# Conv, attention and expert block on 8 cores: a last norm from accumulated row sums, one PSUM bank per norm tile, and new orders

## The chip, the cores and the metric

The kernel runs on the 8 cores of one Trainium2 chip. Every core computes one sequence of the batch by itself; nothing is exchanged. The time is that of the slowest core, in microseconds, the median of several runs.

## What is computed

Each core has one sequence `x` of 750 tokens with 128 features. Three blocks follow each other; all activations stay on the core.

```python
# block 1: bottleneck convolution, two norms, pooling
h = silu(conv1d(xt, w_compress, b_compress))            # 128 -> 64
h = silu(conv1d(h, w_main, b_main, padding=1))          # 64 -> 64, 3 taps
h = conv1d(h, w_expand, b_expand)                       # 64 -> 128
y = layer_norm(h + x, g_conv_norm, b_conv_norm)
y = layer_norm(gelu(y @ w_ff1.T + b_ff1) @ w_ff2.T + b_ff2 + y, g_ff_norm, b_ff_norm)
h = maxpool(y, window=3, stride=1)                      # 748 tokens
# block 2: linear attention with decay, 8 heads of 16, on the norm of h
h = h + rmsnorm(attention(layer_norm(h))) * norm_scale
# block 3: experts, on the norm of h ("the last norm")
f = layer_norm(h) * g + b
h = h + shared(f) + sum over 2 of 8 experts of weight_e * (swiglu(f @ in.T) @ out_e.T)
```

The attention keeps a running state: per head a cumulative sum of log decays over the tokens, and a cumulative sum of k times v, both carried from the first half of the sequence to the second.

## The kernel before

The 750 tokens are cut in two chunks, `c` = 0 (384 tokens) and `c` = 1 (366), each of three tiles of up to 128 tokens. Chunk `c` owns four of the eight PSUM banks (`bank(c, n)`). Every engine has its own program. For each engine a generator `steps(c)` yields at the named steps `STEPS` (compress, conv, ln1, y, ff1, ln2, z, pool, ln3, hn, v, qk, ktm, cum, the attention's s0 to t2, at, out, res, f, gate, h0 to h3, shared, cnt, e0 to e5), and `walk` runs the two chunks' generators in the order of a string in `ORDERS` with the letters 0, 1 and w (a piece of the split weights). So those strings set which chunk's step stands when in each engine's queue; semaphores make a consumer wait for its producer, one set for each chunk. DMA queues matter only at the start (loads) and the end (stores).

`FILLS` gives, by chunk and step, how many multiplications without use TensorE runs ahead of that step: `keep_busy` multiplies a constant tile of 256 columns into a bank that is free there (`FREE_BANK`).

A norm of the front part (ln1, ln2, ln3; `residual`, `projected`, `square`, `normalise`) works so: TensorE multiplies by a centring matrix (the mean goes out in the matmul), the three tiles stand side by side in one bank (`j * NC1`), ScalarE squares each tile and accumulates the row sums in `var`, GpSimd (POOL) raises `var` to -0.5 (`rstd`), VectorE multiplies (`ntm`), TensorE transposes back, and another engine evacuates (`y`, `z`, `n3`).

The last norm (steps res and f): VectorE scales the attention's output (`o_scaled`, `o2`), adds it to `held` (the tokens' residual) with the factor `rrms` that POOL made of ScalarE's squares (`ss`), then takes `bn_stats` and `bn_aggr` of each tile, makes `f_ve`, POOL makes `f_rstd`, VectorE subtracts and multiplies (`ntf`, in the trace f_normed), TensorE transposes (L391), ScalarE adds scale and bias (`f`). The masks of the attention (L993) and the states (L1000, L1003) of chunk 1 are done by VectorE in the same stretch.

In the expert part an expert unit (e0 to e5: half the experts for one tile) is six products of 512 columns (L683 to L685); even units are summed by VectorE (L1119), odd ones by ScalarE (L826) and POOL. Routing takes an exponential of ScalarE, which needs another table of functions than silu.

Of the kernel before, what the change touches and what calls it, by code (L numbers as in the profile page):

```python
# [17 lines left out]
ALU = mybir.AluOpType  # L18
# [4 lines left out]
POOL = 3  # L23
OUT_LEN = SEQ - POOL + 1
TILE = 128
# [28 lines left out]

WCOLS = {}


def _layout():
# [34 lines left out]
    PE="00w101010010100100010100100010110001010100111110010011001101000111101101110110111",  # L93
    ACT="00101001010100010010001100100101010100101111001001110001010010111110110111010111",
    DVE="010ww0010w101010ww0w00w1011000w010ww010111000w001110100111110001100100110111110110011100111",
    POOL="0001101000000ww01w1110100w1101w00ww0000111101110001w101011010100010111100011110010110111",
# [9 lines left out]
FREE_BANK = dict(compress=2, conv=1, ln1=0, y=0, ff1=1, ln2=3, z=0, pool=0, ln3=1, hn=2, v=3, qk=3, ktm=1, cum=2, s0=3,  # L106
# [9 lines left out]
    "f_steps pe_f f_ready f_high f_low pe_gate route route_exp "  # L116
# [9 lines left out]
def build(nc, wpack, wsplit, brow, bexp, x, out):  # L126
    with ExitStack() as ctx:
# [12 lines left out]
        def vec(name, p0=0, p1=D):  # L140
# [29 lines left out]
        cum = both("cum", [D, TILES, HEADS])  # L170
        ktm = both("k_tm", [D, TILES, D])
# [9 lines left out]
        f_st, f_mv = both("f_stats", [D, TILES, 6]), both("f_mv", [D, TILES, 2])  # L181
# [114 lines left out]
        def _(pool):  # L296
# [63 lines left out]
        def _(pe):  # L360
# [23 lines left out]
            def steps(c):  # L384
# [14 lines left out]
                def residual(src, at, b):  # L399
# [5 lines left out]
                def projected(src, name, b):  # L405
# [821 lines left out]
```

## Time and profile before

| | |
|---|---|
| time, median of 3 runs | 103.97 us (103.74 to 104.11) |
| time of the profiled execution | 104.12 us |
| its span on the slowest core (core 6) | 102.3 us |
| spans of the 8 cores | 101.3 to 102.3 us |
| busy: PE, DVE, ACT, POOL | 96.6, 62.4, 46.1, 35.9 us |
| mean granted TensorE clock, core 6 | 1.000 |

PE is TensorE, DVE VectorE, ACT ScalarE, POOL GpSimd. All rows are of the slowest core, times in us from the start of its span. Matmul ends are modelled, and matmuls overlap; the distance from one start to the next is what a matmul costs. A single precision product is two records.

### The profile page before, as it was taken

Reading aid. Unit: us, or ns where it says so; the run is one execution under the profiler, and the core shown is the slowest. Engines: PE = TensorE matmul, PEld = TensorE weight load, DVE = VectorE, ACT = ScalarE, POOL = GpSimd, SP = SyncE. Lnnn points to the kernel's source line nnn. Section 1 sums busy time; section 2 is a strip of 40 time slices with the busy share of each in tenths; the row PEclk is TensorE's granted clock in tenths of the full one; section 3 lists DMA queues with packets and bytes.
Section 4 is the critical chain, followed back from the end, with each engine's and each line's share of the span. In section 5 each row is a group of like instructions: output and inputs, shape, how many; then the busy total and the mean of one; then the engine's idle time right before and its main releaser. Section 6 shows DMA issues by size and latency. Waiting matters only on the chain.

```text
span 102.3 us, 1894 instructions; the slowest of 8 cores (101.3 to 102.3 us)
## 1 busy us (share of the span) xinstructions
PE 96.6 (94%) x688; PEld 79.2 (77%) x688; DVE 62.4 (61%) x202; ACT 46.1 (45%) x137; POOL 35.9 (35%) x60
## 2 busy tenths in 40 slices
PE   4999999999999999999999989999999999999960
PEld 4944779889859656787548979999899889888850
DVE  4603268690379878686596944994664697408281
ACT  5033579138774343572311049255079656133600
POOL 4700301404970077003023030333303297407780
PEclk9999999999999999999999999999999999999999
DMA  2989920000000000000000000000000000000011
GB/s 18 276 196 263 317 91 6 0 0 0 0 6 6 0 0 0 0 0 6 0 0 0 0 6 0 0 0 0 0 3 0 6 3 26 26 0 0 0 51 48
DMA packets 1750, 3.47 MB, mean 34 GB/s; under 512 B 205, under 2 KB 1483, under 8 KB 1613
## 3 DMA queue, kind: packets, MB, share of 16 engines
q1 hardware_dynamic: 1597, 3.25, 11.9%
q10 hardware_dynamic: 144, 0.11, 0.4%
q8 instruction: 5, 0.08, 0.4%
q14 instruction: 4, 0.03, 0.1%
HBM read 2.97 MB, written 0.38 MB: 33 GB/s over the span
## 4 chain that ended last, share of the span: by engine, by line
PE 88%; DVE 6%; ACT 1%; issue 1%; DVEq 0%
PE PS L367 17%; PE PS L540 7%; PE PS L683 5%; PE PS L685 5%; PE PS L684 5%; PE PS L402 4%; PE PS L561 3%; PE PS L634 3%; PE PS L635 3%; PE PS L639 3%; PE PS L391 3%; PE PS L653 3%; PE PS L580 2%; PE PS L424 2%; PE PS L408 2%; PE PS L555 2%
## 5 line engine op out<-in xcount | busy, mean ns | idle before, releaser
L367 PE MATMUL PS<-busy 128*128 128x256 f32 x145 | 24.5, 307 | 1.5 <-DVE busy L839 1.5
L367 PEld LDWEIGHTS PS<-busy 128*128 128x128 f32 x145 | 20.5, 203 | 2.2 <-DVE busy L839 1.5
L327 POOL TENSOR_TENSOR rstd<-var,weights 128x3 f32<-128x3 f32 x6 | 5.2, 866 | 23.0 <-ACT squares L706 23.0
L318 POOL TENSOR_TENSOR w_lo<-split_staged,w_hi 128x384 fp32r<-128x384 f32 x8 | 8.1, 1022 | 6.3 <-DVE w_hi L914 6.3
L826 ACT ACTIVATE scores<-PS,comb 128x128 f32<-128x128 f32 x20 | 5.7, 368 | 9.2 <-PE PS L685 9.2
L683 PE MATMUL PS<-w_hi,h_hi 128*128 128x512 f32 (+1 forms) x26 | 9.9, 379 | 0.0
L684 PE MATMUL PS<-w_lo,h_hi 128*128 128x512 f32 (+1 forms) x26 | 9.8, 377 | 0.0
L685 PE MATMUL PS<-w_hi,h_lo 128*128 128x512 f32 (+1 forms) x26 | 9.8, 377 | 0.0
L993 DVE TENSOR_TENSOR scores<-PS,weights 128x512 f32<-128x512 f32 x12 | 7.7, 686 | 2.0 <-PE PS L540 1.9
L1119 DVE SCALAR_TENSOR_TENSOR held<-PS,comb,held 128x128 f32<-128x128 f32 x12 | 4.1, 345 | 7.0 <-PE PS L685 6.9
L540 PE MATMUL PS<-q_own,k 64*128 64x512 f32 x24 | 7.6, 641 | 0.0
L926 DVE TENSOR_TENSOR normed<-PS,rstd 128x384 f32<-128x384 f32 x6 | 3.3, 554 | 5.3 <-POOL rstd L327 5.3
L706 ACT ACTIVATE squares<-PS 128x130 f32<-128x130 f32 x18 | 4.8, 275 | 3.3 <-PE PS L480 3.0
L347 POOL TENSOR_TENSOR scores<-scores 128x256 f32<-128x256 f32 x5 | 3.7, 735 | 5.6 <-ACT scores L826 5.6
L685 PEld LDWEIGHTS PS<-w_hi,h_lo 128*128 128x128 f32 x26 | 4.9, 188 | 1.0
L684 PEld LDWEIGHTS PS<-w_lo,h_hi 128*128 128x128 f32 x26 | 4.9, 188 | 0.8
L683 PEld LDWEIGHTS PS<-w_hi,h_hi 128*128 128x128 f32 x26 | 4.9, 188 | 0.8
L634 PE MATMUL PS<-f_hi,w_hi 128*128 128x384 f32 x16 | 5.5, 342 | 0.0
L635 PE MATMUL PS<-f_hi,w_lo 128*128 128x384 f32 x16 | 5.4, 336 | 0.0
L774 ACT ACTIVATE num<-PS 128x256 f32<-128x256 f32 x6 | 2.3, 380 | 5.1 <-PE PS L561 5.1
L337 POOL TENSOR_TENSOR f_lo<-f,f_hi 128x384 fp32r<-128x384 f32 x2 | 2.0, 1002 | 7.1 <-DVE f_hi L1062 7.1
L341 POOL TENSOR_TENSOR h_lo<-q_exp,h_hi 128x384 fp32r<-128x384 f32 x2 | 2.0, 1008 | 6.4 <-ACT h_hi L802 6.4
(203 smaller groups left out, 225.3 us busy)
## 6 DMA issues: line engine op xcount, KB each, us to landing
split_staged<-wsplit SPq DMA_DIRECT2D x1, 1536.0 KB, 11.0
weights<-wpack SPq DMA_DIRECT2D x1, 705.0 KB, 7.9
out<-held SPq DMA_DIRECT2D x4, 64.0 KB
x<-x_cm SPq DMA_DIRECT2D x1, 192.5 KB, 3.4
x<-x_cm SPq DMA_DIRECT2D x1, 183.5 KB, 4.3
weights<-wpack SPq DMA_DIRECT2D x1, 161.0 KB, 3.3
weights<-wpack ACTq DMA_DIRECT2D x1, 104.0 KB, 3.6
out<-held SPq DMA_DIRECT2D x1, 63.0 KB
```

The costliest lines, as they stand in the source:

```text
L318: TT(w_lo[:, cols], staged[:, cols], w_hi[:, cols].bitcast(F32), ALU.subtract).then_inc(w_low, 1)
L327: TT(rstd[c][:, :], var[c][:, :], w("halfneg"), ALU.pow).then_inc(s["rstd_ready"], 1)
L367: mm(PS[:, CB * c + FREE_BANK[name], 0:BUSY], busy[:, 0:D], busy[:, :], start=True, stop=True)
L540: mm(PS[:, B + 2 + r, :].rearrange("p (a n) -> p a n", a=GH), k[c][rows, tile(j)], q_own[c][rows, :, tile(j)], start=True, stop=True, tile ...
L634: mm(dst, part(name, 0, lo, hi), f_hi[c][:, :], start=True, stop=False)
L635: mm(dst, part(name, 1, lo, hi), f_hi[c][:, :], start=False, stop=False)
L683: mm(dst, hi, part("expert_out", 0, *cols), start=hh == 0, stop=False)
L684: mm(dst, hi, part("expert_out", 1, *cols), start=False, stop=False)
L685: last = mm(dst, lo, part("expert_out", 0, *cols), start=False, stop=hh == 1)
L706: last = A(junk[c][:, j, 0:width], bank(c, (2, 1, 3)[n], j * width, (j + 1) * width), ACT.Square, scale=D ** -0.5, accum_out=var[c][:, j:j ...
L826: last = A(prod[c][k % 2][:, e, :], bank(c, 1, e * D, (e + 1) * D), ACT.Identity, scale=comb[c][:, j, 1, e:e + 1])
L993: V.tensor_tensor(sm[c][j % 2][:, b, :, :], src, causal, ALU.mult).then_inc(s["masked"], 1)
```

## The change

The last norm no longer takes `bn_stats`: each residual add accumulates its row sum (`accum_out`), VectorE makes a shift of it, and ScalarE squares the shifted tile and accumulates, straight into `f_ve`. In the front part each norm tile has a bank of its own and its own signal, ScalarE squares a tile as soon as it is there, and other intermediates move to bank 0. h is transposed a step later. For chunk 1 the log decays of chunk 0 are summed by POOL (`logl_sum`) and enter with one product; chunk 0's last state is added to chunk 1's first by VectorE, no longer multiplied in for each tile. In chunk 1 the exponential of the routing and what follows from it move behind the four hidden steps. All four order strings and the fill table are new, and the call that issues the fills named "pool" is gone.

```diff
+F_SCALE = ((1.0 + EPS) / D) ** 0.5
...
-    DVE="010ww0010w101010ww0w00w1011000w010ww010111000w001110100111110001100100110111110110011100111",
+    DVE="ww10000w011w01w001w1001100w001000ww00w110110000w1100101101001111100010100111111110110100111",
...
 FILLS = [
-    dict(compress=14, y=9, ln2=3, z=3, pool=2, ln3=2, hn=14, v=3, ktm=6, cum=2, s0=1, f=24, gate=4, h0=1, cnt=3, e0=1),
-    dict(y=18, ln2=1, pool=5, cum=1, out=4, f=11, gate=6, h0=1, e5=6),
+    dict(compress=13, conv=1, y=8, ff1=1, z=5, pool=26, hn=1, v=2, ktm=1, cum=5, s0=2, out=3, f=3, e1=1, e2=3),
+    dict(y=13, ff1=1, z=13, pool=29, ln3=2, hn=4, out=3, gate=2, h0=1, h1=1, e5=1),
 ]
...
+                    if name == "ktm" and c == 0:
+
+                        pool.wait_ge(s["log_ready"], 1)
+                        last_rows = rows_of(0, TILES - 1)
+                        TT(logl_sum[:, :], logl[0][:, 0, :], logl[0][:, 1, :], ALU.add).then_inc(logl_summed, 1)
+                        pool.wait_ge(logl_summed, 1)
+                        TT(logl_sum[0:last_rows, :], logl_sum[0:last_rows, :], logl[0][0:last_rows, TILES - 1, :],
+                           ALU.add).then_inc(logl_summed, 1)
...
-                        mm(PS[:, B + b, j * NC1:(j + 1) * NC1], src[:, at + j * TILE:at + (j + 1) * TILE], w("center"),
-                           start=j == 0, stop=False, skip_group_check=True)
...
+                        mm(PS[:, B + 1 + j, 0:NC1], src[:, at + j * TILE:at + (j + 1) * TILE], w("center"), start=True,
+                           stop=False)
...
-                        last = mm(PS[:, B + b, j * NC1:(j + 1) * NC1], src[:, tile(j)], W[0:HALF + 1, lo:hi],
-                                  start=False, stop=j == TILES - 1, skip_group_check=True)
-                    last.then_inc(s["pe_ln"], 1)
+                        mm(PS[:, B + 1 + j, 0:NC1], src[:, tile(j)], W[0:HALF + 1, lo:hi], start=False,
+                           stop=True).then_inc(s["pe_ln"], 1)
...
                 yield "z"
-                keep_busy(c, "pool")
-                pe.wait_ge(b_split, 8)
-                bias("eps", 3)
                 yield "pool"
                 keep_busy(c, "ln3")
...
-                to_tm(h[c], 0, "pe_htm")
                 yield "ln3"
                 keep_busy(c, "hn")
 
+                to_tm(h[c], 0, "pe_htm")
                 pe.wait_ge(s["norm_ready"], 3)
...
+                    pe.wait_ge(logl_summed, 2)
+                    mm(place, w("ones"), logl_sum[:, :].unsqueeze(1).broadcast_to([D, TILES, HEADS]), start=True,
+                       stop=False, skip_group_check=True)
...
-                    if c:
-                        pe.wait_ge(S["state_ready"][0], state_steps(TILES - 1))
+                    if c and j == 0:
+                        pe.wait_ge(S["state_ready"][0], state_steps(0, TILES - 1))
                         mm(place, q[c][:, tile(j)], state[TILES - 1][:, :], start=first, stop=False, skip_group_check=True)
...
                 def square(n, width):
-                    act.wait_ge(s["pe_ln"], n + 1)
                     for j in range(TILES):
-                        last = A(junk[c][:, j, 0:width], bank(c, (2, 1, 3)[n], j * width, (j + 1) * width), ACT.Square,
+                        act.wait_ge(s["pe_ln"], TILES * n + j + 1)
+                        last = A(junk[c][:, j, 0:width], bank(c, 1 + j, 0, width), ACT.Square,
                                  scale=D ** -0.5, accum_out=var[c][:, j:j + 1])
...
                 yield "out"
+                for j in range(TILES):
+                    act.wait_ge(s["f_shifted"], 1 if j < TILES - 1 else 2)
+                    last = A(junk[c][:, j, 0:D], held[c][:, j, :], ACT.Square, bias=f_shift[c][:, j:j + 1], scale=F_SCALE,
+                             accum_out=f_ve[c][:, j:j + 1])
+                last.then_inc(s["var_ready"], 1)
                 yield "res"
...
+                if c:
+                    exponentials()
                 yield "shared"
...
-                for j in range(TILES):
-                    V.scalar_tensor_tensor(held[c][:, j, :], o2[c][:, j, :], rrms[c][:, j:j + 1], held[c][:, j, :],
-                                           ALU.mult, ALU.add).then_inc(s["f_steps"], 1)
-                for j in range(TILES):
-                    dve.wait_ge(s["f_steps"], j + 1)
-                    V.bn_stats(f_st[c][:, j, :], held[c][:, j, :]).then_inc(s["f_steps"], 1)
...
+                steps_of = [slice(0, TILES - 1), slice(TILES - 1, TILES)]
+                for tiles in steps_of:
+                    for j in range(TILES)[tiles]:
+                        V.scalar_tensor_tensor(held[c][:, j, :], o2[c][:, j, :], rrms[c][:, j:j + 1], held[c][:, j, :],
+                                               ALU.mult, ALU.add,
+                                               accum_out=f_sum[c][:, j:j + 1]).then_inc(s["f_steps"], 1)
+                    dve.wait_ge(s["f_steps"], tiles.stop)
+                    V.tensor_scalar(f_shift[c][:, tiles], f_sum[c][:, tiles], -F_SCALE / D, EPS * D ** -0.5, ALU.mult,
+                                    ALU.add).then_inc(s["f_shifted"], 1)
+                V.tensor_scalar(f_mean[c][:, :], f_sum[c][:, :], 1.0 / D, None, ALU.mult).then_inc(s["f_shifted"], 1)
                 yield "res"
```

What the strings do to the queues is seen in the instructions' order. On VectorE, from the values `vd` of chunk 1 to the masks of its third tile (scores are the masks of chunk 1, o_scaled to f_normed the last norm of chunk 0), before:

```order
L979 TENSOR_TENSOR vd<-PS,vd 128x24x16
L993 TENSOR_TENSOR scores<-PS,weights 128x512 x4
L1024 TENSOR_TENSOR o_scaled<-PS,weights 128x384
L1000 TENSOR_TENSOR state<-PS,weights 128x136
L1031 SCALAR_TENSOR_TENSOR held<-o_scaled,rrms,held 128x128 x3
L1035 BN_STATS f_stats<-held 128x6 x3
L1038 BN_AGGR f_mv<-f_stats 128x2 x3
L1042 TENSOR_SCALAR f_ve<-f_mv 128x3
L1047 TENSOR_SCALAR f_normed<-held,f_mv,f_rstd 128x128 x3
L993 TENSOR_TENSOR scores<-PS,weights 128x512 x2
```

and with the change:

```order
L1002 TENSOR_TENSOR vd<-PS,vd 128x24x16
L1016 TENSOR_TENSOR scores<-PS,weights 128x512 x2
L1049 TENSOR_TENSOR o_scaled<-PS,weights 128x384
L1058 SCALAR_TENSOR_TENSOR held,f_sum<-o_scaled,rrms,held 128x128 x2
L1062 TENSOR_SCALAR f_shift<-f_sum 128x2
L1058 SCALAR_TENSOR_TENSOR held,f_sum<-o_scaled,rrms,held 128x128
L1062 TENSOR_SCALAR f_shift<-f_sum 128x1
L1064 TENSOR_SCALAR f_mean<-f_sum 128x3
L1016 TENSOR_TENSOR scores<-PS,weights 128x512 x2
L1069 TENSOR_SCALAR f_normed<-held,f_mean,f_rstd 128x128 x3
```

Two of the four masks now stand behind the residual adds of chunk 0, and the state product stands behind f_normed.

On TensorE, from the attention output of chunk 1's second tile (L561, the products of scores and vd) to the gate of chunk 0 (L615), before:

```order
L561 MATMUL PS<-scores,vd 32x128 x8
L572 MATMUL PS<-state,q 128x136
L580 MATMUL PS<-weights,num 128x68 x2
L367 MATMUL PS<-busy 128x256 x24
L391 MATMUL PS<-weights,f_normed 128x128 x3
L367 MATMUL PS<-busy 128x256 x4
L414 MATMUL PS<-brow_r,ones 128x30
L615 MATMUL PS<-weights,f 128x10 x3
```

and with the change, from its first tile (L573) on:

```order
L573 MATMUL PS<-scores,vd 32x128 x8
L552 MATMUL PS<-q_own,k 128x512 x2
L379 MATMUL PS<-busy 128x256 x3
L403 MATMUL PS<-weights,f_normed 128x128 x3
L567 MATMUL PS<-vd,k_tm 128x136
L573 MATMUL PS<-scores,vd 32x128 x8
L425 MATMUL PS<-brow_r,ones 128x30
L627 MATMUL PS<-weights,f 128x10 x3
```

The transposes of f_normed stand ahead of chunk 1's second tile instead of behind it, with 3 fills ahead of them for 24.

On ScalarE, from the last norm's `f` of chunk 1 to its silus, before:

```order
L788 ACTIVATE f<-PS,weights 128x384
L792 ACT_TABLE_LOAD
L792 ACTIVATE rt_1<-rt_1 128x24
L793 ACT_TABLE_LOAD
L799 ACTIVATE max_1<-PS 128x384
L799 ACTIVATE n_1<-PS 128x384
```

and with the change:

```order
L805 ACTIVATE f<-PS,weights 128x384
L820 ACTIVATE max_1<-PS 128x384
L820 ACTIVATE n_1<-PS 128x384
L823 ACTIVATE h_hi<-q_exp 128x384
L820 ACTIVATE max_1<-PS 128x384
L823 ACTIVATE h_hi<-k_exp 128x384
L829 ACTIVATE counts<-rt_1 128x3x8 x2
L820 ACTIVATE n_1<-PS 128x384
L810 ACT_TABLE_LOAD
L810 ACTIVATE rt_1<-rt_1 128x24
L837 ACTIVATE counts_cm<-PS 128x384
```

One of the two table loads is gone, the other and the exponential stand behind the four silus and ahead of the copy counts_cm.

## Rows read from the trace of the kernel before

**Rows 1.** The page: span, and busy time of each engine.

```profile
span 102.3 us, 1894 instructions; the slowest of 8 cores (101.3 to 102.3 us)
...
PE 96.6 (94%) x688; PEld 79.2 (77%) x688; DVE 62.4 (61%) x202; ACT 46.1 (45%) x137; POOL 35.9 (35%) x60
```

**Rows 2.** The page: the chain that ended last, by engine.

```profile
PE 88%; DVE 6%; ACT 1%; issue 1%; DVEq 0%
```

**Rows 3.** The page, costliest groups: count, busy us, mean ns, idle before.

```profile
L367 PE MATMUL PS<-busy 128*128 128x256 f32 x145 | 24.5, 307 | 1.5 <-DVE busy L839 1.5
```

**Rows 4.** Timeline, all engines, 49 to 59 us: start, duration, what, [idle before].

```profile
50.12 0.28 ACT L782 ACTIVATE squares<-PS 128x130 f32<-128x130 f32 x1 [1.61 <-PE PS L600]
...
51.09 0.85 POOL L331 TENSOR_TENSOR rrms<-ss,weights 128x3 f32<-128x3 f32 x1 [4.00 <-ACT squares L782]
51.17 1.29 DVE L993 TENSOR_TENSOR scores<-PS,weights 128x512 f32<-128x512 f32 x2 [0.81 <-PE PS L540]
...
52.38 0.55 DVE L1024 TENSOR_TENSOR o_scaled<-PS,weights 128x384 f32<-128x384 f32 x1
...
53.31 0.87 DVE L1031 SCALAR_TENSOR_TENSOR held<-o_scaled,rrms,held 128x128 f32<-128x128 f32 x3
...
55.02 0.17 DVE L1042 TENSOR_SCALAR f_ve<-f_mv 128x3 f32<-128x3 f32 x1
...
55.27 0.85 POOL L334 TENSOR_TENSOR f_rstd<-f_ve,weights 128x3 f32<-128x3 f32 x1 [3.33 <-DVE f_ve L1042]
55.27 3.12 PE L367 MATMUL PS<-busy 128*128 128x256 f32 x24
56.15 0.86 DVE L1047 TENSOR_SCALAR f_normed<-held,f_mv,f_rstd 128x128 f32<-128x128 f32 x3 [0.96 <-POOL f_rstd L334]
...
58.23 0.49 PE L391 MATMUL PS<-weights,f_normed 128*128 128x128 f32 x3
```

**Rows 5.** Timeline of PE over the whole span.

```profile
1.52 3.36 PE L367 MATMUL PS<-busy 128*128 128x256 f32 x14 [1.52 <-DVE busy L839]
...
40.33 0.45 PE L414 MATMUL PS<-brow_r,ones 128*128 128x408 f32 x1
...
46.15 0.79 PE L527 MATMUL PS<-logl,weights 128*128 128x24 f32 x6
46.79 0.38 PE L525 MATMUL PS<-logl,weights 128*128 128x24 f32 x2
```

**Rows 6.** Timeline, all engines, 71 to 78 us.

```profile
73.85 0.86 DVE L1047 TENSOR_SCALAR f_normed<-held,f_mv,f_rstd 128x128 f32<-128x128 f32 x3 [0.97 <-POOL f_rstd L334]
...
74.16 1.47 PE L367 MATMUL PS<-busy 128*128 128x256 f32 x11
...
75.47 0.49 PE L391 MATMUL PS<-weights,f_normed 128*128 128x128 f32 x3
...
76.69 1.28 ACT L792 ACT_TABLE_LOAD   x1
```

**Rows 7.** Timeline, all engines, 22 to 28 us.

```profile
23.38 0.28 ACT L706 ACTIVATE squares<-PS 128x130 f32<-128x130 f32 x1 [1.41 <-PE PS L480]
...
24.19 0.20 ACT L706 ACTIVATION_READ_ACCUMULATOR squares<-PS 128x1 f32 x1
...
24.47 0.85 POOL L327 TENSOR_TENSOR rstd<-var,weights 128x3 f32<-128x3 f32 x1 [5.30 <-ACT squares L706]
...
26.55 0.49 ACT L743 ACTIVATE n<-PS 128x384 f32<-128x384 f32 x1 [0.48 <-PE PS L391]
```

**Rows 8.** Timeline of PE, 84 to 103 us.

```profile
88.18 0.40 PE L683 MATMUL PS<-w_hi,h_hi 128*128 128x512 f32 x1
...
89.58 0.40 PE L683 MATMUL PS<-w_hi,h_hi 128*128 128x512 f32 x1
```

**Rows 9.** Timeline of DVE over the whole span.

```profile
96.78 0.35 DVE L1119 SCALAR_TENSOR_TENSOR held<-PS,comb,held 128x128 f32<-128x128 f32 x1 [2.04 <-PE PS L685]
```

**Rows 10.** Busy time by stretch: PE, PEld, DVE, ACT, POOL; granted clock, DMA.

```profile
20.00:30.00 10.00, 9.69 (x70) 7.97 (x68) 5.33 (x13) 5.98 (x21) 5.24 (x6) 1.00 0.00 1
```

More of the change, by code:

```diff
@@ L432, in steps @@
                 pe.wait_ge(pads, PADS)
-                residual(xs[c], c, 2)
+                if c:
+                    pe.wait_ge(folded, 1)
+                    pe.wait_ge(padded, 7)
+                residual(xs[c], c)
                 pe.wait_ge(s["h1_ready"], 2 - c)
                 for p, a, b in token_halves(n_front):
-                    mm(PS[p:p + HALF, B + 1, 0:b - a], w("conv01"), h1[c][:, a:b], start=True, stop=False)
+                    mm(PS[p:p + HALF, B, 0:b - a], w("conv01"), h1[c][:, a:b], start=True, stop=False)
                 for p, a, b in token_halves(n_front):
-                    last = mm(PS[p:p + HALF, B + 1, 0:b - a], w("conv2", p0=HALF), h1[c][HALF:D, a + 1:b + 1], start=False,
+                    last = mm(PS[p:p + HALF, B, 0:b - a], w("conv2", p0=HALF), h1[c][HALF:D, a + 1:b + 1], start=False,
                               stop=True)
@@ L459, in steps @@
                 last.then_inc(s["pe_ff1"], 1)
-                residual(y[c], 0, 1)
+                residual(y[c], 0)
                 yield "ff1"
@@ L518, in steps @@
                 if c:
-                    pe.wait_ge(S["log_ready"][0], 1)
-                earlier = [(0, j, 0) for j in range(TILES)] if c else []
-                earlier += [(c, j, j + 1) for j in range(TILES - 1)]
-                for n, (of, j, first) in enumerate(earlier):
-                    if (of, j) == (c, 0):
-                        pe.wait_ge(s["log_ready"], 1)
-                        mm(place, w("tri"), logl[c][:, :, :], start=n == 0, stop=False, skip_group_check=True)
-                    rows = rows_of(of, j)
-                    last = mm(place[:, first:TILES, :], w("ones", p1=rows),
-                              logl[of][0:rows, j, :].unsqueeze(1).broadcast_to([rows, TILES - first, HEADS]),
-                              start=(of, j) == (0, 0) and c == 1, stop=(of, j) == (c, TILES - 2), skip_group_check=True)
+                    pe.wait_ge(logl_summed, 2)
+                    mm(place, w("ones"), logl_sum[:, :].unsqueeze(1).broadcast_to([D, TILES, HEADS]), start=True,
+                       stop=False, skip_group_check=True)
+                pe.wait_ge(s["log_ready"], 1)
+                mm(place, w("tri"), logl[c][:, :, :], start=c == 0, stop=False, skip_group_check=True)
+                for j in range(TILES - 1):
+                    last = mm(place[:, j + 1:TILES, :], w("ones"),
+                              logl[c][:, j, :].unsqueeze(1).broadcast_to([TILE, TILES - 1 - j, HEADS]),
+                              start=False, stop=j == TILES - 2, skip_group_check=True)
                 last.then_inc(s["pe_cum"], 1)
@@ L718, in steps @@
                 for p, a, b in token_halves(n_front):
-                    last = A(h2[c][0:HALF, a:b], PS[p:p + HALF, CB * c + 1, 0:b - a], ACT.Silu, bias=vec("main", p, p + HALF))
+                    last = A(h2[c][0:HALF, a:b], PS[p:p + HALF, CB * c, 0:b - a], ACT.Silu, bias=vec("main", p, p + HALF))
                 last.then_inc(s["h2_ready"], 1)
@@ L736, in steps @@
                 square(2, NC1)
-                act.wait_ge(s["pe_htm"], 1)
-                A(held[c][:, :, :], tiled(bank(c, 0, 0, WIDE)), ACT.Identity).then_inc(s["held_ready"], 1)
                 if c == 0:
@@ L741, in steps @@
                 yield "ln3"
+                act.wait_ge(s["pe_htm"], 1)
+                A(held[c][:, :, :], tiled(bank(c, 0, 0, WIDE)), ACT.Identity).then_inc(s["held_ready"], 1)
                 act.wait_ge(s["pe_y"], 3)
@@ L811, in steps @@
                     yield f"h{u}"
+                if c:
+                    exponentials()
                 yield "shared"
```

103 lines of the change are left out of this document (59 added, 44 removed).

## The prediction, made before the changed kernel ran

> **What bounds the kernel now.** I read the page first: span, busy shares, chain. PE is busy 96.6 of 102.3 us [rows 1], and the chain that ended last lies on PE for 88% [rows 2]. That looks like a kernel bound by matmuls. It is not: one group of PE, the fill multiplications of L367, has 145 instructions that compute nothing [rows 3]. Behind the start a fill takes about 0.12 us from start to start (24 in 2.96 us, 55.27 to 58.23, [rows 4]), at the start 0.24 us (14 in 3.36 us, [rows 5]). They stand where PE would wait, so the chain runs through them and hides the latency they cover. The question at each stage is: when is the data ready that the next real matmul wants, and is PE still filling then?
>
> So next I read the timeline where the fills are many. Last norm of chunk 0 [rows 4]: the squares behind the output projection start at 50.12, rrms is done at 51.94, but VectorE does two masks of chunk 1 first (51.17 to 52.46), then o_scaled, a state product, and only at 53.31 the residual adds; statistics end at 55.19, POOL's power takes 55.27 to 56.12, the normalised tiles are done at 57.01. PE, with 24 fills, transposes at 58.23: 1.2 us too late. Chunk 1 is alike [rows 6]: tiles done at 74.71, 11 fills, transposes at 75.47. In the third norm of the front part [rows 7] the squares end at 24.39 and the power at 25.32.
>
> **The change part by part.** The sum follows milestones: at each, PE or the engine it waits for is given its new time by adding durations of rows along the new order, from the milestone before. The number at a part's head is how much earlier than before the kernel then stands at its end.
>
> *Fills.* The table still adds to 145, but the change drops the call that issues the ones named "pool" (26 and 29), so 90 are issued. 55 fills at 0.12 us are 6.6 us of PE time. It is not a gain by itself; PE can now be at the next matmul when its data is.
>
> *Front part, three norms of chunk 0: -0.65 us.* With a bank and a signal for each tile, the squares of tiles 0 and 1 run while PE does the rest. In [rows 7] the squares begin behind all three tiles and take 1.0 us (23.38 to 24.39, of which only the last row stands there); with tiles arriving some 0.25 us apart all but about 0.5 us is hidden, -0.4 us a norm where nothing else is in the way. In the first norm ScalarE's conv input of chunk 1 is ahead, so it gives some 0.3, with one cold fill less about 0.1 more. In the second that is lost: ScalarE first does chunk 1's squares. It comes back there (fewer fills, earlier tiles), and h_0 is ready 0.3 to 0.4 earlier. In the third POOL has chunk 1's power just in front, so that the power of chunk 0 starts at about 23.65 against 24.47. The moved transposition of h puts its copy ahead of n_0 (+0.15). n_0 starts at about 25.9 against 26.55. The three row multiplications of 130 columns in place of one of 390 cost PE less than 0.1 us, while it would wait.
>
> *Attention of chunk 0, front of chunk 1: -1.5.* q, k and their copies move with n_0 (-0.65). Chunk 1's pooling and the first matmul of its third norm now stand ahead of chunk 0's cumulation, not between its score products, and 8 fills stand between the q and k products and the cumulation where 13 stood: the decay weights of chunk 0 are there some 1.1 us earlier. vd_0 is done at 33.1; VectorE turns to chunk 1's norm tiles (to 33.85), then to four masks of 0.64 us each as their scores come (to 36.5). PE waits a little for the second of them, starts chunk 0's first state product at 35.75, then two score products (1.05), and its second attention step at 37.8, since chunk 1's norm tiles are turned earlier and not in between. That step takes 1.0 us, and the bias of chunk 1's V starts at some 38.8 against 40.33 [rows 5].
>
> *Cumulation of chunk 1: -1.5.* Three "ones" products of chunk 0's rows (6 records, 0.79 us busy) become one, as the two records of 0.38 behind them [rows 5]: 0.4 us less, since POOL has summed the rows; two small POOL adds (no row has their size; each between nothing and the 0.85 us of a 128x3 power [rows 7], and I take 0.4) lie in a stretch where POOL has no power to do; full price would still end 8 us before chunk 1's cumulation. The last two states of chunk 0 are no longer multiplied in separately (two products, 0.2 to 0.25 us each); an add of 0.3 us on VectorE replaces them, behind which nobody waits for now. But ScalarE copies at_cm ahead of the decay exponential, which gives 0.4 back on the mask side. at_0 follows chunk 0's last state, which moves by 1.4. The squares of the output projection start at 48.65 against 50.12: still -1.5.
>
> *Last norm of chunk 0: -3.85 at the transposes.* VectorE now has o_scaled ahead of the second mask pair: mask pair to 49.8, o_scaled to 50.35, rrms at 50.5, adds from 50.55. Then the new statistics: two adds, a shift, the third add, a shift, a mean (an add 0.29 in the row of three, the small ones 0.17 each as f_ve), and three squares on ScalarE, which end 1.9 us after the first add starts. The old ones took 53.31 to 55.19, also 1.9. So the edit that names the change is worth nothing in length; it frees VectorE of 0.4 us. POOL's power starts at 52.6 against 55.27, f_normed is done at 54.35 against 57.01 (-2.65), since the masks of tile 1 now end at 53.3. With 3 fills in place of 24 PE is there at 54.4: another -1.2. What is late next: PE stands idle some 1.3 us at 51.4, waiting for those masks, with no fill. Unknown here is what an accumulating add on VectorE costs. No row shows one; the nearest is ScalarE's accumulator read of 0.20 us [rows 7]. From 0 to 0.2 us an add, so 0 to 0.6 on the chain; I take 0.1.
>
> *Last norm of chunk 1: -4.2 at the first expert product, -3.65 at the transposes.* Gate, hidden layer and attention's rest move as they are, VectorE's masks delaying f_hi a little; the cover of 3 fills ahead of the shared bias goes. The first expert product starts at 67.15 by this account, 4.2 earlier. One more expert unit now stands ahead of chunk 1's transposes, in place of 11 fills: 1.40 us a unit (88.18 to 89.58, [rows 8]) against 1.3. f_normed of chunk 1 is done at 71.1, PE transposes at 71.8 against 75.47.
>
> *Rest: -4.8.* From chunk 1's transposes on there is one expert unit less (-1.40), three fills less in front of the last units, and about 0.3 us of waits for the hidden products more. ScalarE's exponential and its table load move behind the four silus; the two loads of 1.28 us that stand in the way of the first silu ([rows 6] has one) leave it. Their new cover is thin: counts_cm is done at 81.1, PE wants it at 81.55. The unit before the last ends at 91.9; VectorE's first product of it starts at 91.95 against 96.78 [rows 9]. The tail behind it is unchanged (adds, four dependent products, store).
>
> Sum: 104.12 - 4.8 = 99.3; that run was 0.15 above the median, so 99.15, and with the accumulating adds 99.3 us again.
>
> The Trainium skill (ScalarE: Activation LUTs, What ACT_TABLE_LOAD costs) charges a drain of 1.38 us on top of 1.28 for each switch. The trace shows none: chunk 1's load at 76.69 takes 1.28 us and the exponential follows [rows 6]. By the page counts_cm would be 0.9 us late for PE and the time 100.2.
>
> **The rivals.**
> *The clock falls (slower end).* At the start a fill of 256 columns takes 0.24 us, the pace of the 1.2 GHz level; afterwards 0.12, that of 2.4 GHz. So a stretch at the lower level costs PE as much again as the work it holds: at the start 14 x 0.12 = 1.7 us for the fills [rows 5], with the first real products an estimated 2.4. Before, PE hardly idles behind the start: 9.69 us busy of the 10 from 20 to 30 [rows 10]. In my account the new kernel idles 0.6 us at 15.7, 0.6 at 48.5 and 1.3 at 51.4, with 55 fills fewer. One fall like the start's: 99.3 + 2.4 = 101.7. Two make 104.1, the time of before; it decides against the change from there on, and a third would make it 106.5. For: no row shows a gap of 1.3 us. Against: 32 fills stay between the front's norms (13, 5, 1, 13), and from 20 to 30, with some waits in it, the granted clock is 1.00 (2.4 GHz) [rows 10].
> The Trainium skill (TensorE: Matmul & The Clock Gate, HAM oscillation) says that a PE that sits waiting between bursts goes back to half clock; by it this mechanism is real; no run here shows yet which gap is enough.
>
> *Orders meet later than by my account.* If the moved masks, or f_hi behind them, are late, the gain of the last norm halves: PE idles at 51.4 for 1.3 us for nothing, and only the overfill of 1.2 and the front's 1.5 stay. 104.1 - 2.7 = 101.4. For: VectorE is the engine with most queued there. Against: VectorE is 61% busy over the span [rows 1] and loses 0.4 us of work here.
>
> *The change does not do what it says.* If the time were PE's real work, removing fills would gain all of 6.6 us: 97.5. Against it stand my idle pieces of some 5 us in sum.
>
> *Fills hidden anyway.* If latencies set everything and my overfill of 1.2 and 0.75 is wrong, only -1.0 from front and cumulation: 103.0.
>
> **How the numbers follow.** Forecast (98.2 to 100.5) 0.55; larger gain, down to 97.3, 0.12; halved gain or one fall (100.5 to 102.5) 0.20; hidden anyway 0.05; two or more falls or a queue that blocks: 0.08, of it 0.03 within 0.3% (about what a measurement tells from no change) and 0.05 slower. Range 97.5 to 101.8 leaves out about 0.2. Faster 0.92, same 0.03, slower 0.05.
>
> **What would show it.** The page should have 90 fills, PE some 7 us less busy, its share at about 91%, the chain with more VectorE and ScalarE. Timeline: n_0 at 25.9, output squares near 48.7, f_rstd of chunk 0 near 52.6, transposes near 54.4 and 71.8, first VectorE product of the last but one unit at 92. Fills of 0.24 us or a granted clock under 1 behind 7 us would show the fall. Wrong would be the whole if the residual adds still started behind both mask pairs, or if an accumulating add took far over 0.35 us.

## The result, and the profile after

The changed kernel takes 101.12 us (median; lowest 100.97) against 103.97 in the same runs: ratio 0.9717, 95% interval 0.9697 to 0.9736. (One more execution of it, 107.32 with one core at 105.5 and all clocks at full, counts in the median and is left out of the ratio.) The forecast was 99.3, range 97.5 to 101.8: faster, as forecast, but 1.8 us short of the likeliest value. The profiled execution took 100.97.

The page, answering to [rows 1 to 3]:

```profile
span 99.2 us, 1791 instructions; the slowest of 8 cores (98.2 to 99.2 us)
...
PE 91.4 (92%) x629; PEld 72.7 (73%) x629; DVE 60.3 (61%) x201; ACT 47.2 (48%) x148; POOL 36.3 (37%) x62
...
PE 82%; ACT 9%; DVE 4%; issue 2%; POOL 1%; DVEq 0%; ACTq 0%
...
L379 PE MATMUL PS<-busy 128*128 128x256 f32 x90 | 18.1, 326 | 1.5 <-DVE busy L862 1.5
```

90 fills are issued, as forecast, and PE is busy 5.2 us less (some 7 were forecast), but the span shrank by only 3.1. Of the chain ScalarE has 9% for 1%, as forecast; VectorE has 4% for 6%, where more was forecast. The last norm of chunk 0 in the timeline (start, duration, what, [idle before]), answering to [rows 4]:

```profile
46.52 0.56 DVE L1044 TENSOR_TENSOR at<-PS,rden 128x384 f32<-128x384 f32 x1
46.84 1.13 PE L552 MATMUL PS<-q_own,k 64*128 64x512 f32 x4
47.90 0.55 PE L604 MATMUL PS<-weights,at 128*128 128x128 f32 x3
48.48 0.49 ACT L790 ACTIVATE at_cm<-PS 128x384 f32<-128x384 f32 x1 [2.68 <-PE PS L604]
48.87 0.23 ACT L778 ACTIVATE vd<-cum 128x24 f32<-128x24 f32 x1
49.03 0.94 PE L612 MATMUL PS<-weights,at_cm 128*128 128x128 f32 x6
49.61 1.28 DVE L1016 TENSOR_TENSOR scores<-PS,weights 128x512 f32<-128x512 f32 x2
50.00 0.28 ACT L794 ACTIVATE squares<-PS 128x130 f32<-128x130 f32 x1 [0.89 <-PE PS L612]
50.44 1.63 PE L552 MATMUL PS<-q_own,k 64*128 64x512 f32 x4 [0.48 <-DVE scores L1016]
50.97 0.85 POOL L343 TENSOR_TENSOR rrms<-ss,weights 128x3 f32<-128x3 f32 x1 [2.55 <-ACT squares L794]
51.93 0.35 DVE L1058 SCALAR_TENSOR_TENSOR held<-o_scaled,rrms,held 128x128 f32<-128x128 f32 x1 [0.45 <-POOL rrms L343]
52.21 0.08 DVE L1058 DVE_READ_ACCUMULATOR held<-o_scaled,rrms,held 128x1 f32 x1
52.80 0.40 ACT L800 ACTIVATE squares<-held,f_shift 128x128 f32<-128x128 f32 x1 [1.91 <-DVE f_shift L1062]
53.20 1.28 DVE L1016 TENSOR_TENSOR scores<-PS,weights 128x512 f32<-128x512 f32 x2
53.88 0.19 ACT L800 ACTIVATION_READ_ACCUMULATOR squares<-held,f_shift 128x1 f32 x1
54.03 1.63 PE L552 MATMUL PS<-q_own,k 64*128 64x512 f32 x4 [0.96 <-DVE scores L1016]
54.14 0.85 POOL L346 TENSOR_TENSOR f_rstd<-f_ve,weights 128x3 f32<-128x3 f32 x1 [2.32 <-ACT squares L800]
55.10 0.86 DVE L1069 TENSOR_SCALAR f_normed<-held,f_mean,f_rstd 128x128 f32<-128x128 f32 x3 [0.61 <-POOL f_rstd L346]
55.59 0.63 PE L379 MATMUL PS<-busy 128*128 128x256 f32 x3
56.06 0.50 PE L403 MATMUL PS<-weights,f_normed 128*128 128x128 f32 x3
```

The adds stand ahead of the second mask pair and wait for rrms alone; PE reaches the transposes 0.1 us after f_normed, no longer 1.2. The milestones of the prediction, each in the slowest core of its run:

| start of | before | after | moved | forecast |
|---|---|---|---|---|
| copy of n_0 | 26.55 | 26.49 | -0.06 | -0.65 |
| V bias, chunk 1 | 40.33 | 40.07 | -0.26 | -1.5 |
| squares of the output projection | 50.12 | 50.00 | -0.12 | -1.5 |
| f_rstd, chunk 0 | 55.27 | 54.14 | -1.13 | -2.65 |
| transposes of f_normed, chunk 0 | 58.23 | 56.06 | -2.17 | -3.85 |
| first expert product | 71.36 | 68.99 | -2.37 | -4.2 |
| transposes of f_normed, chunk 1 | 75.47 | 73.71 | -1.76 | -3.65 |
| first product of the last unit but one | 96.78 | 93.95 | -2.83 | -4.8 |

The cores of one run differ by up to 1 us at every one of them, and the offset is there by the first norm (its power starts between 11.11 and 12.12 before, 10.56 and 11.58 after). Medians over the eight cores give -0.10, -0.31, -0.18, -1.18, -2.24, -2.39, -1.76, -2.87. So two thirds of the miss are made by 50 us: up to there -1.5 was forecast and nothing came; behind it -3.3 was forecast and -2.7 came.

The third norm of chunk 0, answering to [rows 7]:

```profile
21.78 0.94 PE L420 MATMUL PS<-weights,ff_hidden 65*128 65x130 f32 x6
22.48 0.53 PE L491 MATMUL PS<-brow_r,ones 128*128 128x130 f32 x3
22.84 0.88 PE L495 MATMUL PS<-weights,h 128*128 128x130 f32 x6
...
23.40 1.73 POOL L331 TENSOR_TENSOR rstd<-var,weights 128x3 f32<-128x3 f32 x2 [4.42 <-ACT squares L718]
...
26.10 0.49 ACT L753 ACTIVATE held<-PS 128x384 f32<-128x384 f32 x1 [0.59 <-PE PS L408]
26.49 0.48 ACT L755 ACTIVATE n<-PS 128x384 f32<-128x384 f32 x1
```

Chunk 1's products (21.78) stand ahead of chunk 0's (22.84), POOL does chunk 1's power first and chunk 0's in the second half of that row, and the copy of h stands ahead of n_0.

### The profile page after: what moved, and what is told of

It is laid out like the page before. It is cut to its first block, busy times and chain, and to the rows that moved or that the text cites. A ratio compares the mean times of both kernels' runs of the same rounds, so it can differ in the third digit from the quotient of the medians.

```text
span 99.2 us, 1791 instructions; the slowest of 8 cores (98.2 to 99.2 us)
## 1 busy us (share of the span) xinstructions
PE 91.4 (92%) x629; PEld 72.7 (73%) x629; DVE 60.3 (61%) x201; ACT 47.2 (48%) x148; POOL 36.3 (37%) x62
## 4 chain that ended last, share of the span: by engine, by line
PE 82%; ACT 9%; DVE 4%; issue 2%; POOL 1%; DVEq 0%; ACTq 0%
PE PS L379 11%; PE PS L552 6%; PE PS L695 6%; PE PS L697 6%; PE PS L696 6%; PE PS L646 3%; PE PS L573 3%; PE PS L420 3%; PE PS L665 3%; PE PS L520 3%; PE PS L647 2%; PE PS L592 2%; PE PS L403 2%; PE PS L651 2%; PE PS L435 2%; PE PS L612 2%
## 5 line engine op out<-in xcount | busy, mean ns | idle before, releaser
L379 PE MATMUL PS<-busy 128*128 128x256 f32 x90 | 18.1, 326 | 1.5 <-DVE busy L862 1.5
L379 PEld LDWEIGHTS PS<-busy 128*128 128x128 f32 x90 | 13.8, 211 | 4.9 <-issue 3.0
L552 PE MATMUL PS<-q_own,k 64*128 64x512 f32 x24 | 8.2, 639 | 1.4 <-DVE scores L1016 1.4
L552 PEld LDWEIGHTS PS<-q_own,k 64*128 64x128 f32 x24 | 2.8, 184 | 2.8 <-issue 2.2
L1158 DVE SCALAR_TENSOR_TENSOR acc_odd<-PS,comb,acc_odd 128x128 f32<-128x128 f32 x12 | 4.1, 344 | 0.0
```

Source lines behind the costliest of these rows:

```text
L379: mm(PS[:, CB * c + FREE_BANK[name], 0:BUSY], busy[:, 0:D], busy[:, :], start=True, stop=True)
L552: mm(PS[:, B + 2 + r, :].rearrange("p (a n) -> p a n", a=GH), k[c][rows, tile(j)], q_own[c][rows, :, tile(j)], start=True, stop=True, tile ...
L1158: V.scalar_tensor_tensor(dst, bank(c, half, e * D, (e + 1) * D), comb[c][:, j, half, e:e + 1], dst, ALU.mult, ALU.add).then_inc(s["acc"], 1)
```

## The experiments

Ratios are to the kernel before in the same runs; the changed kernel has 0.9717, so 0.01 more is 1.04 us lost.

**e1.** In the kernel before:

```diff
-    dict(... s0=1, f=24, ...), dict(... out=4, f=11, ...)
+    dict(... s0=1, f=14, ...), dict(... out=4, f=5, ...)
```

> The kernel before with one edit: the fills ahead of the last norm's transposes go from 24 to 14 (chunk 0) and from 11 to 5 (chunk 1). Theory A (overfill): PE was still filling 1.2 us after f_normed of chunk 0 was done and 0.75 us after that of chunk 1, so the transposes start as soon as the data is there (chunk 0 near 57.1 against 58.23) and the time falls by 1.2 to 1.9, to some 102.4. Theory B (the gain of the change comes from its new statistics, banks and sums): the fills hide latency and nothing else, 103.9. Theory C (every fill is PE time): also 1.9 us here, 102.0, so this run separates A from B only.

102.46 us, 0.9845 (0.9821 to 0.9868). Theory A: in the kernel before, two numbers in a table bring 1.6 us, where the whole change brings 2.9. Chunk 0's transposes stand 1.80 behind the start of f_rstd, where it was 2.96. Theory C (every fill is PE time) is not told from A by this run; e5 does that.

**e2.** The changed code, with the strings of ORDERS and the numbers of FILLS of before (the four fills of ln2 are moved to z, where a bank is free, and the seven named pool go with their call).

```diff
 ORDERS = dict(
-    PE="00w101010010110010100100010000101001011001101010100111001101000011111101111010111",
+    PE="00w101010010100100010100100010110001010100111110010011001101000111101101110110111",
...
-    dict(compress=13, conv=1, y=8, ff1=1, z=5, pool=26, hn=1, v=2, ktm=1, cum=5, s0=2, out=3, f=3, e1=1, e2=3),
+    dict(compress=14, y=9, z=6, ln3=2, hn=14, v=3, ktm=6, cum=2, s0=1, f=24, gate=4, h0=1, cnt=3, e0=1),
```

> The changed kernel's code (statistics, banks and signals by tile, log sum, first-state add, late exponential of chunk 1) with the four order strings of before and its numbers of fills, but for the seven named pool that have no call any more. Theory A (the schedule and the fills carry the gain): 103.5, between 102.9 and 104.1; the parts bring a few tenths each at most. Theory B (the code edits carry it): 101 to 101.8. If the new code needs its new orders to work at all, it comes out above 104.1.

104.65 us, 1.0060 (1.0039 to 1.0082): the third case, without the new orders the code edits together cost 0.6. What each does alone in the old schedule was not run. f_rstd of chunk 0 starts at 56.88, 2.61 behind the first add (1.96 before), since ScalarE's old order has the copy `num` (55.27) ahead of the new squares (55.55). The overfill of 24 swallows most of the delay: transposes at 58.78 against 58.23.

**e3.** In the changed kernel, the three bn_stats, three bn_aggr and f_ve of before instead of sums, shifts and ScalarE's squares.

```diff
-                    last = A(junk[c][:, j, 0:D], held[c][:, j, :], ACT.Square, bias=f_shift[c][:, j:j + 1], scale=F_SCALE,
-                             accum_out=f_ve[c][:, j:j + 1])
...
+                    V.bn_stats(f_st[c][:, j, :], held[c][:, j, :]).then_inc(s["f_steps"], 1)
```

> The changed kernel with the last norm's statistics as before (three adds, three bn_stats, three bn_aggr, f_ve, all on VectorE), everything else as changed. Theory A (the statistics edit is worth nothing in length): the old chain measured 1.88 us from the first add to the end of f_ve, the new one 2.14, so f_rstd starts as early or 0.2 us earlier, the moved masks some 0.4 later: 101.1, between 100.8 and 101.4. Theory B (the statistics on ScalarE are the gain): over 102.

107.14 us, over 102 as theory B has it, but not for its reason: in each of seven executions two to five of the eight cores show a mean granted clock of 0.935 to 0.979, the others 0.989 to 1.00 with spans of 98.7 to 99.9. No ratio can be given; e6 repeats it with the fall taken away.

**e4.** In the string of VectorE, written out by steps:

```diff
-w cum.1 s0.1 out.0 res.0 s1.1 f.0 n0.1 s2.1
+w cum.1 s0.1 s1.1 out.0 res.0 f.0 n0.1 s2.1
```

> The changed kernel with one move on VectorE: the masks of chunk 1's second tile stand ahead of o_scaled and the residual adds of chunk 0 again, as before. Theory A (the moved masks are a good part of the gain): the adds start near 53.1 against 51.93, f_rstd near 55.3 against 54.14, transposes near 57.2 against 56.06; the time rises by 0.6 to 1.1, to 101.7 to 102.2. Theory B (PE's idle 0.96 us at 54.03, which the early masks take away, is worth as much as the later norm costs): 101.1 or less.

106.85 us, 1.0244 (1.0213 to 1.0276), far over both theories, though the last norm is where theory A puts it (adds 53.10, f_rstd 55.32, transposes 57.19). PE in one core, and that core's busy time from 58 to 64 (PE, PEld, DVE, ACT, POOL, granted clock):

```profile
57.19 0.90 PE L403 MATMUL PS<-weights,f_normed 128*128 128x128 f32 x3 [2.77 <-DVE f_normed L1069]
```

```profile
58.00:64.00 6.00, 6.00 (x37) 5.33 (x37) 2.49 (x10) 2.57 (x4) 0.99 (x1) 0.50 0.00 0
```

PE idled 2.77 us. The granted clock falls to 0.50 (the 1.2 GHz level) in the second half of that idle piece or up to 1.3 us behind it, and comes back between 64 and 67.5 us, on all eight cores.

**e5.** A fill call ahead of chunk 1's third score products:

```diff
                 yield "out"
+                keep_busy(c, "res")
                 yield "res"
...
+    dict(... out=3, res=8, f=3, ...)
```

> The changed kernel with 8 more fills on TensorE ahead of the score products that wait 0.96 us for the masks at 54.03 (98 fills instead of 90); nothing else. After e4, whose PE idled 2.77 us ahead of the transposes and whose granted clock was 0.50 from 58 to 64 behind it, the question is whether the changed kernel itself pays for its idle pieces. Theory A: its granted clock is 1.00 there, so the cover costs and brings nothing, 101.1 (100.8 to 101.4). Theory B (a fill costs PE time wherever it stands): 8 x 0.12 more, 102.1.

101.09 us, 0.9704 (0.9686 to 0.9722): theory A. Eight fills over a wait cost nothing that can be told from the noise, and the changed kernel, with its clocks at 0.99 or more, lost nothing to them.

**e6.** e3, and the fill call of e5 with 12:

```diff
+    dict(... out=3, res=12, f=3, ...)
```

> e3 again (the old statistics on VectorE in the changed kernel), with 12 fills over the wait for the masks, which was 1.48 us in e3 and behind which three cores fell to a granted clock of 0.50 from 58 to 64, while the others kept 1.00 and spans of 98.8 to 99.7. Theory A (statistics worth nothing in length; e3's 107.1 was the clock alone): no core falls, and the time is 101.1 to 101.9, the upper end if the masks' 0.5 us of delay reaches the end. Theory B (the new statistics are a gain of their own): over 102.3 with every clock at 1.00.

101.82 us, 0.9785 (0.9770 to 0.9801), every core at 0.99 or more: theory A, near its upper end. The old statistics are shorter, 1.96 from the first add to f_rstd against 2.21, and yet 0.7 us is lost, by VectorE's queue:

```profile
54.10 1.28 DVE L1012 TENSOR_TENSOR scores<-PS,weights 128x512 f32<-128x512 f32 x2
54.27 0.85 POOL L346 TENSOR_TENSOR f_rstd<-f_ve,weights 128x3 f32<-128x3 f32 x1 [2.07 <-DVE f_ve L1063]
55.02 1.54 PE L552 MATMUL PS<-q_own,k 64*128 64x512 f32 x4
```

In this core everything stands 0.38 later than in the rows of the changed kernel (rrms 51.35 against 50.97). Less that, the power starts 0.25 earlier, but the masks 0.52 and the score products behind them 0.61 later, and these stand ahead of the transposes on PE.

**e7.** e4, and

```diff
-    dict(... out=3, f=3, ...)
+    dict(... out=3, f=23, ...)
```

> e4 again (the masks of chunk 1's second tile ahead of the residual adds of chunk 0), with 23 fills ahead of the transposes of f_normed instead of 3, over the 2.77 us that PE idled there. Theory A: e4's 106.9 is two things, the later norm (transposes at 57.19 against 56.06, so +1.1) and the lower clock behind the idle stretch (the rest, 4.6); with the fills the granted clock stays 1.00 and the time is 101.7 to 102.3. Theory B (the order of the masks is the larger part): over 103.5.

102.55 us, 0.9845 (0.9830 to 0.9861), clocks at 0.99 or more: theory A, slightly over its range. The order of the masks is worth 1.3 us; the other 4.1 of e4 (the difference of the ratios) go with the clock.

**e8.** In the changed kernel, the exponential and its VectorE parts at the gate and hidden steps for both chunks:

```diff
-                if c == 0:
+                if True:
                     exponentials()
                     nc.scalar.preload_act_table_set("silu_and_others")
...
-                if c:
-                    exponentials()
```

> The changed kernel with the exponential of the routing of chunk 1 and what follows from it back at the gate step and the hidden steps, as before. ScalarE then does a table load of 1.28, the exponential of 0.22 and a second load of 1.28 between f (done at 74.91) and the first silu, which starts near 77.7 against 76.93. Theory A: the 0.8 us reach the end, less what other waits hide: 101.5 to 102.1. Theory B (hidden behind the products of f): 101.1.

102.13 us, 0.9817 (0.9801 to 0.9833): theory A, 1.0 us. ScalarE and PE of its slowest core:

```profile
74.48 0.67 ACT L805 ACTIVATE f<-PS,weights 128x384 f32<-128x384 f32 x1 [0.94 <-PE PS L403]
75.17 1.28 ACT L810 ACT_TABLE_LOAD   x1
76.51 0.23 ACT L810 ACTIVATE rt<-rt 128x24 f32<-128x24 f32 x1
76.75 1.28 ACT L814 ACT_TABLE_LOAD   x1
78.05 0.49 ACT L820 ACTIVATE max<-PS 128x384 f32<-128x384 f32 x1
```

```profile
79.18 0.44 PE L646 MATMUL PS<-f_hi,w_hi 128*128 128x384 f32 x1 [0.71 <-DVE q_exp L1100]
```

The silu follows f by 2.9 us, and PE waits 0.71 for what it frees. Against that, the changed kernel's load lies late and under cover (its silu starts 2.02 us after f):

```profile
81.09 1.28 ACT L810 ACT_TABLE_LOAD   x1
82.38 0.22 ACT L810 ACTIVATE rt<-rt 128x24 f32<-128x24 f32 x1
82.51 0.47 ACT L837 ACTIVATE counts_cm<-PS 128x384 fp32r<-128x384 f32 x1
```

**e9.** In the string of ScalarE (cum.1 is the exponential of L778, at.0 the copy at_cm):

```diff
-at.0 cum.1 s0.1 out.0 res.0
+cum.1 at.0 s0.1 out.0 res.0
```

> The changed kernel with one move on ScalarE: chunk 1's decay exponential, whose input was ready at 47.44, ahead of the copy at_cm of chunk 0 (48.48), behind which it stood until 48.87. Theory A (this order ate the gain of the cumulation): the values vd and the first masks of chunk 1 come some 1.1 and 0.9 us earlier (masks near 48.7 against 49.61), PE's wait of 0.48 at 50.44 goes, but the residual adds still wait for rrms at 51.93 and the moved masks stand behind them, so the end gains 0 to 0.4: 100.9. Theory B (the masks of chunk 1 bound the last norm): the whole 0.9 reaches f_rstd and the end, 100.2. Theory C: no effect on masks, they wait for the score product instead; 101.1.

106.23 us, 1.0206 (1.0186 to 1.0226). Two cores of the profiled execution, PE and the stretch from 58 to 64. Core 0:

```profile
53.38 2.58 PE L552 MATMUL PS<-q_own,k 64*128 64x512 f32 x4 [1.99 <-DVE scores L1016]
```

```profile
58.00:64.00 6.00, 6.00 (x36) 5.59 (x37) 1.64 (x8) 2.39 (x5) 1.00 (x1) 0.50 0.00 0
```

and core 2:

```profile
52.94 1.63 PE L552 MATMUL PS<-q_own,k 64*128 64x512 f32 x4 [2.00 <-DVE scores L1016]
```

```profile
58.00:64.00 6.00, 6.00 (x52) 5.56 (x51) 4.45 (x15) 3.79 (x9) 1.03 (x2) 1.00 0.01 3
```

Same program, same gap, other clock. The masks did come 1.4 us earlier (core 2, measured from the first conv_out), but the adds still waited for rrms, so PE's waits of 0.48 and 0.96 met in one of 2.0.

**e10.** Each square waits for the third tile's signal:

```diff
-                        act.wait_ge(s["pe_ln"], TILES * n + j + 1)
+                        act.wait_ge(s["pe_ln"], TILES * n + TILES)
```

> The changed kernel in which ScalarE's squares of the three front norms wait for all three tiles, as before, while banks and orders stay as changed. Theory A (signals by tile are worth little, since fills and chunk 1's power stand behind them): norm by norm the squares start 0.3 to 0.5 later, the front's fills take up most of it and n_0 moves by 0.2 to 0.5: 101.4, between 101.1 and 101.8. Theory B (the banks by tile carry the front): n_0 1 us later or more, 102.3.

101.86 us, 0.9782 (0.9767 to 0.9797), at the upper end of theory A: the signals by tile are worth 0.7 us. From the first norm's power to n_0 it takes 15.24, in the changed kernel 14.91, before 14.60; the power itself starts 3.35, 2.96 and 3.35 behind the first conv_out. So the signals give 0.39 in the first norm and 0.33 from there to n_0. Without them the changed kernel would take 0.64 more than before on that second piece: what else is new there (orders, fills, rows by tile) costs that much. No run parts these.

**e11.** e9's move, `f=12`, and in the strings of PE, ScalarE and VectorE:

```diff
-PE   out.0 s1.1 n0.1 res.0 s2.1 f.0 n1.1 gate.0 t0.1
+PE   out.0 s1.1 n0.1 res.0 s2.1 n1.1 f.0 t0.1 gate.0
-ACT  s0.1 out.0 res.0 s1.1 n0.1 s2.1 f.0 n1.1 gate.0
+ACT  s0.1 out.0 s1.1 n0.1 res.0 s2.1 n1.1 f.0 gate.0
-DVE  s0.1 out.0 res.0 s1.1 f.0 n0.1 s2.1 gate.0
+DVE  s0.1 out.0 s1.1 res.0 n0.1 s2.1 f.0 gate.0
```

> A version that should beat both: e9's move, and then the masks of chunk 1's second tile between o_scaled and the residual adds, where VectorE waits 0.45 us or more for rrms, its third tile's masks and first state ahead of f_normed, chunk 1's second attention step ahead of the transposes of f_normed on TensorE, and 12 fills there instead of 3. Theory A (PE's work of 0.9 us moves into the norm's latency, which is the same length): f transposes stay near 56.1, what follows comes 0.5 to 0.9 earlier, 100.3 (99.9 to 100.8). Theory B (the expert part's first steps are bound by their own chain, and the moved work leaves a hole there): 101.1 or more. If VectorE is late with the adds because of the masks in front, transposes go beyond 56.6 and the time over 101.4.

101.44 us, 0.9738 (0.9722 to 0.9755): theory B, no better. o_scaled waits for the squares, so the masks behind it end late and the adds start 1.62 after rrms' start against 0.96. That the 0.9 us of PE work moved ahead of the transposes pays for this and no more is argued.

**e12.** e9, and the fill call of e5 with 16:

```diff
+    dict(... out=3, res=16, f=3, ...)
```

> e9 again (the decay exponential of chunk 1 ahead of the copy at_cm) with 16 fills over PE's wait for the masks, which e9 made one piece of 2.00 us where the changed kernel has 0.48 and 0.96 apart, and behind which six of eight cores fell to a granted clock of 0.50. In e9's two cores that kept 1.00 the transposes of f_normed start 9.19 after chunk 1's first score products, in the changed kernel 9.22: the earlier masks gave the norm nothing. Theory A (the clock alone made e9 5 us slower): every core keeps 1.00 and the time is that of the changed kernel or 0.1 to 0.3 less, 100.9 (100.7 to 101.2). Theory B (a wait of e9's order costs as well): over 101.5 at full clock.

101.03 us, 0.9708 (0.9685 to 0.9732): theory A, 5.2 us less than e9. The transposes of f_normed start 9.20 behind chunk 1's first score products, in the changed kernel 9.22: at full clock, too, the earlier masks bring the norm nothing. PE, and the same stretch:

```profile
52.06 2.18 PE L379 MATMUL PS<-busy 128*128 128x256 f32 x16
54.17 1.59 PE L552 MATMUL PS<-q_own,k 64*128 64x512 f32 x4
```

```profile
58.00:64.00 6.00, 6.00 (x55) 5.56 (x55) 4.31 (x18) 3.19 (x6) 2.00 (x2) 1.00 0.01 3
```

Like e5 it can't be told from the changed kernel; no version here is shown to beat it. One thing is left open: each pair without and with fills ran on two chips (e3 and e4 on one, e6 and e7 on another, e9 and e12 likewise). The kernel before took 104.02 to 104.12 us on all of them, but that the fills and not the chip took the fall away is not shown apart.

## Why the prediction was right, and where it was wrong

*What bounds: right.* Data latencies with fills over them, not matmuls. 55 fewer fills are 6.6 us of PE time and the end moved by 2.9; e5 and e12 add 8 and 16 fills at no cost, e1 takes 16 away for 1.6. The rival that removing fills gains all of 6.6 is out.

*Overfill: right.* "Another -1.2" at chunk 0's transposes: -1.04 between f_rstd and transposes in the table, -1.16 in e1.

*Front, "-0.65 us": failed, -0.06.* The step that failed is "the power of chunk 0 starts at about 23.65"; it starts at some 24.27. The account saw that chunk 1's power is in front but not that its products, and the three eps rows, are in front on PE too. The squares of chunk 0 so start at 23.32 against 23.38. And of the 0.20 that the power does gain, the transposes of h, put ahead of the norm's on PE (25.57), leave 0.07: those are at 25.90 against 25.97. That the squares overlap was right, and e10 prices it at 0.7; what eats it is the order.

*Attention of chunk 0, "-1.5": failed, -0.26.* The decay weights were 0.32 earlier, not 1.1. Most of the rest is the front's miss: the cumulation waits for k_tm's copy, which ends at 31.96 against 32.03, so the five fills less give only what stood behind that copy, some 0.3. Chunk 1's norm tiles (0.55 us at 33.86) then stand ahead of the masks, which begin at 34.32 against 34.39. And the second score products, with chunk 1's transposes (35.09) now in front of them on PE, start at 35.51 against 35.48, where the account has the second masks done by 36.5:

```profile
32.01 0.30 PEld L537 LDWEIGHTS PS<-logl,weights 128*128 128x128 f32 x2 [0.19 <-ACT k_tm L775]
...
35.51 1.27 PE L552 MATMUL PS<-q_own,k 64*128 64x512 f32 x4
36.67 1.29 DVE L1016 TENSOR_TENSOR scores<-PS,weights 128x512 f32<-128x512 f32 x2 [1.07 <-PE PS L552]
```

*Cumulation of chunk 1, "still -1.5": failed, -0.12.* The one product for three and the two POOL adds (0.20 us each, at the cheap end of the bound) did work: chunk 1's score products start at 46.84 against 47.91. But that is the masks' side. The norm hangs on at_0, the attention output of chunk 0, and "at_0 follows chunk 0's last state, which moves by 1.4" failed with the attention: at_0 is done at 47.08 against 47.31. On PE the score products now stand ahead of its transposes, where before they stood behind; the rows of before:

```profile
46.75 0.56 DVE L1019 TENSOR_TENSOR at<-PS,rden 128x384 f32<-128x384 f32 x1
47.46 0.52 PE L592 MATMUL PS<-weights,at 128*128 128x128 f32 x3
47.91 1.13 PE L540 MATMUL PS<-q_own,k 64*128 64x512 f32 x4
...
49.26 0.83 PE L600 MATMUL PS<-weights,at_cm 128*128 128x128 f32 x6
```

At_0 is transposed at 47.90 in place of 47.46 and waits 0.8 us for that; the output projection starts at 49.03 against 49.26, in both kernels 1.95 behind at_0. The prediction follows ScalarE's swap (at_cm ahead of the decay exponential, "0.4 back on the mask side") and does not name PE's. By e9 and e12 the masks' side was worth nothing. No run turns PE's swap back. By these rows, as an estimate, the transposes alone in front bring nothing, since the score products then stand ahead of the projection as before (47.2 + 0.45 + 1.35 = 49.0); with the score products behind the projection too, it could start at some 48.4 (at_cm 0.58 behind the transposes, the projection 0.55 behind the start of at_cm).

*Last norm, "-3.85 at the transposes", 2.35 of it made there: 2.05 measured.* The mechanism was right. e7: the masks behind the adds are worth 1.3. The statistics' length was mis-sized: an accumulating add every 0.28 us as without, reads of 0.08, but squares from SBUF with a pointer bias of 0.39 each where PSUM ones take 0.28; 2.21 from first add to power, not 1.9 plus 0.1. "Worth nothing in length" held, it is even 0.25 longer; that it "frees VectorE" was named and given no price. e6: 0.7 us, since the masks wait in the same queue.

*Rest, -0.6 beyond the expert product: -0.46.* One unit more ahead of chunk 1's transposes and the exponential behind the silus. e8 prices the latter at 1.0 us. Its cover is as thin as forecast: counts_cm is done at 82.98, PE takes it at 83.54. The Trainium skill (ScalarE: Activation LUTs, What ACT_TABLE_LOAD costs) adds a drain of 1.38 us to each switch; the trace does not agree: in e8 the exponential starts 0.06 us behind the first load, the second load at 76.75, as the exponential ends, and the silu 0.02 behind it.

*The clock rival: a real mechanism, absent in this kernel, and priced at about half.* Core-executions with a mean clock under 0.98, by PE's idle pieces between 50 and 57:

| kernel | idle pieces, us | cores that fell |
|---|---|---|
| changed, e8, e10 | 0.48, 0.96 | 0 of 96 |
| e3 | 0.48, 1.48 | 26 of 56 |
| e9 | 2.00 | 38 of 48 |
| e4 | 0.48, 2.77 | 48 of 48 |
| e5, e6, e7, e12 (fills over them) | 0.48 each or less | 0 of 160 |

The prediction priced a fall at 2.4 from the start's stretch; e4 less e7 is 4.1 and e9 less e12 is 5.2. The fall lasts longer, from some 57 to 66 us in e4 and 53 to 67 in core 0 of e9, with PE busy throughout. That the start runs at the lower level is read from the pace of its fills alone: the granted clock in the rows of the start is 1.00. The Trainium skill (TensorE: Matmul & The Clock Gate, HAM oscillation) says that a PE waiting between bursts goes back to half clock; the trace agrees behind waits of 2.0 and 2.77 us.

*Faster at 0.92: right, with the size taken from sums that lean on each other.* The halved-gain rival's 101.4 came nearer than 99.3, though not by its mechanism. The single edits don't add: undone one at a time they cost 1.3, 1.0, 0.7 and 0.7 (e7, e8, e6, e10), more than the change gains, while all the code in the old schedule costs 0.6.

## What to carry to other kernels

Count fills against the time when the data of the next matmul is ready, and take those behind it away first; but keep or add fills over the long waits, because two short waits that merge can cost more than both (here 0.48 and 0.96 us apart cost no clock, one of 2.0 did on 38 of 48 cores). When an order is rewritten, list for every moved product what is now behind it and follow each of those to its end, on PE above all, before crediting a gain upstream: a shorter step pays only as far as the next queue. And price work taken off an engine by what waits behind it there, not by the length of the chain it was in.

## What was unexpected of the hardware

The clock's fall is a matter of the core and the execution: in e9 two cores with the same gap of 2.0 us showed 0.50 and 1.00 behind it. DVE's accumulator read took 0.08 us and did not lengthen the spacing of the adds; ScalarE's took 0.19 to 0.22. A POOL add of 128x8 took 0.20 us, a POOL power of 128x3 0.85.
